# Rows turned two pieces ahead, and work moved between queues, in a fused attention and mixture-of-experts layer

**Trace summary.** The page is one execution under the profiler, slowest core; times in us unless marked ns, Lnnn a source line. Parts: engine busy times, 40 slices in busy tenths (PEclk is TensorE's granted clock), DMA queues, the critical chain, the costliest instruction groups (busy, mean ns, idle before and its releaser), DMA issues.

```text
span 510.6 us, 8600 instructions
## 1 busy us (share of the span) xinstructions
PE 436.1 (85%) x3223; PEld 212.8 (42%) x3223; DVE 292.8 (57%) x727; ACT 404.7 (79%) x499; POOL 145.7 (29%) x152
## 2 busy tenths in 40 slices
PE   1975889879999999899999999997999998899750
PEld 1875222223222323222122212225788886687630
DVE  6798694676534554522475542115778869556571
ACT  1468879878999989999989999998687788678420
POOL 6111000210060000058891432012233420028760
PEclk9998999999999999999999999999899999999895
DMA  7505911000010200014453021604576775764611
GB/s 196 172 22 182 401 39 20 6 8 12 12 54 1 72 6 7 10 35 156 195 227 115 24 71 51 208 6 129 157 246 217 240 242 198 241 226 124 239 57 41
DMA packets 24729, 59.53 MB, mean 117 GB/s; under 512 B 3512, under 2 KB 11112, under 8 KB 20848
## 3 DMA queue, kind: packets, MB, share of 16 engines
q0 software_dynamic: 6992, 37.75, 21.9%
q1 hardware_dynamic: 14480, 14.67, 9.9%
q10 hardware_dynamic: 3216, 6.55, 3.5%
HBM read 35.88 MB, written 20.99 MB: 111 GB/s over the span
## 4 chain that ended last, share of the span: by engine, by line
PE 32%; ACT 27%; issue 13%; POOL 6%; DVE 5%; DMA 0%; ACTq 0%; DVEq 0%; POOLq 0%
ACT probs L673 25%; PE pv L1415 8%; PE ring L1437 7%; PE pv L1453 6%; POOL y_got L588 6%; PE ring L1398 4%; PE misc L1217 3%; DVE probs L1186 1%; PE misc L1307 1%; PE misc L1316 1%; DMA y_got<-y_sorted,y_index 0%; ACT h_sb L695 0%; DVE h_lo L1175 0%; POOL w_parts L541 0%; ACT h_hi L700 0%
## 5 line engine op out<-in xcount | busy, mean ns | idle before, releaser
L673 ACT ACTIVATE probs<-ring 128x1024 f32<-128x1024 f32 (+10 forms) x316 | 270.4, 1024 | 21.7 <-PE ring L1398 20.9
L1415 PE MATMUL pv<-probs,v_op 128*32 128x512 f32 (+11 forms) x1376 | 158.6, 533 | 9.5 <-DVE probs L1186 8.3
L1398 PE MATMUL ring<-q_op,k_op 64*128 64x512 bf16 (+11 forms) x688 | 107.2, 348 | 13.6 <-ACT probs L673 6.5
L1186 DVE TENSOR_TENSOR probs<-probs,mask 128x400 f32<-128x400 f32 (+11 forms) x76 | 46.2, 629 | 73.3 <-ACT probs L673 73.0
L1398 PEld LDWEIGHTS ring<-q_op,k_op 64*128 64x128 bf16 x688 | 27.0, 93 | 143.4 <-ACT probs L673 123.6
L1175 DVE TENSOR_TENSOR h_lo<-h_sb,h_hi 128x1024 fp32r<-128x1024 f32 x42 | 51.1, 1219 | 17.5 <-ACT h_hi L700 17.5
L513 POOL DMA_INDIRECT x_sorted<-xn,slots x24 | 24.6, 1025 | 123.5 <-DVE slots L1075 117.1
L1453 PE MATMUL pv<-h_hi,w_parts 128*128 128x512 f32 x160 | 53.8, 397 | 0.0
L1415 PEld LDWEIGHTS pv<-probs,v_op 128*32 128x32 f32 x1376 | 27.9, 108 | 53.7 <-issue 38.0
L700 ACT CAST h_hi<-h_sb 128x1024 fp32r<-128x1024 f32 x42 | 44.1, 1050 | 1.3
L695 ACT ACTIVATE h_sb<-ring,b_of 128x512 f32<-128x512 f32 x52 | 32.9, 683 | 14.6 <-PE ring L1437 13.3
(11 more groups left out here) (199 smaller groups left out, 479.9 us busy)
## 6 DMA issues: line engine op xcount, KB each, us to landing
w_dram<-w_out POOLq DMA_DIRECT2D x8, 1024.0 KB, 4.2
w_parts<-w_dram POOLq DMA_DIRECT2D x8, 1024.0 KB, 5.4
x_sorted<-o_sb ACTq DMA_DIRECT2D x1, 6400.0 KB, 22.5
raw<-in_L_ffn_w_dram SPq DMA_DIRECT2D x16, 256.0 KB, 4.4
y_sorted<-y_rows SPq DMA_DIRECT2D x13, 256.0 KB, 5.6
sums<-o_sb SPq DMA_DIRECT2D x128, 16.0 KB
xnT<-gates_dram SPq DMA_DIRECT2D x8, 256.0 KB, 3.6
x_sb<-_attn_hidden_states_dram SPq DMA_DIRECT2D x4, 256.0 KB, 3.6
```

The source lines that it names most:

```text
L673: nc.scalar.activation(to, of, ACT.Exp).then_inc(ring_drained, 1)
L1186: nc.vector.tensor_tensor(p_cols, p_cols, mask[:, kt:kt + 1, m0:m0 + c1 - c0].to_broadcast([P, G, c1 - c0]), ALU.min).then_inc(masked, 1)
L1398: ins = nc.tensor.matmul(to, k_op[rows, 2 * g + c, P * kt:P * kt + P], q_op[rows, u % 2, c, c0:QB], start=True, stop=True, tile_position=( ...
L1415: ins = nc.tensor.matmul(pv[32 * k:32 * k + 32, c0:QB], v_op[:, kt, col:col + 32], probs[:, n % 3, k, c0:QB], start=(kt == 0), stop=(kt == ...
```

**Timings so far.**

- median of 3 runs: 511.92 us (510.97 to 513.36)
- profiled execution, its own time: 512.29 us
- its span: 510.6 us
- mean granted TensorE clock: 0.976
- PE busy: 436.1 us (85%)
- ACT busy: 404.7 us (79%)
- DVE busy: 292.8 us (57%)
- POOL busy: 145.7 us (29%)

**Task.**

```python
def _allowed_mask(T):                      # CHUNK_FRAMES = 100, LOOKAHEAD_FRAMES = 50
    pos = jnp.arange(T)
    chunk = pos // CHUNK_FRAMES
    return (chunk[None, :] <= chunk[:, None]) | (pos[None, :] <= pos[:, None] + LOOKAHEAD_FRAMES)

# attention: q, k, v of layernorm(x), 16 heads of 8
scores = jnp.einsum('bqhd,bkhd->bhqk', q, k)
attn = jax.nn.softmax(jnp.where(allowed[None, None, :, :], scores, neg), axis=-1)
out = jnp.einsum('bhqk,bkhd->bqhd', attn, v).reshape(B, T, D)
x = x + out @ Wo + bo

# experts: on layernorm(x), E = 8, top 2, F = 512
probs = jax.nn.softmax(jnp.einsum('bsd,ed->bse', x, gate_w), axis=-1)
topk_probs, topk_idx = jax.lax.top_k(probs, 2)
oh = jax.nn.one_hot(topk_idx, 8, dtype=x.dtype)
h = jax.nn.gelu(jnp.einsum('bsd,fed,bske->bskf', x, w1, oh) + jnp.take(b1, topk_idx, axis=0))
y = jnp.einsum('bskf,def,bske->bskd', h, w2, oh) + jnp.take(b2, topk_idx, axis=0)
x = x + jnp.sum(y * topk_probs[..., None], axis=-2)
```

**Change tried.** The turn of rows 1 moves into the last attention unit, and pass m turns rows m+2 instead of m+1, with the split on VectorE moved alike. In the first pass the values of the last two attention steps go ahead of the second half of the first layer. The weight loads of the last two passes (19 and 20) move from behind the eighth gather to behind the fifth and the eighth. The stores of the first three blocks move from GpSimd to ScalarE, behind its other work. Four of the last unit's eight moves of head sums go from SyncE to ScalarE, ahead of its first Gelu, and the normalisation waits for both. GpSimd's loop that loads rows and weights is not touched.

```diff
@@ at_step, top level
 at_step(FIRST_STEP[-1] + 6, "rows_turn", 0)
+at_step(FIRST_STEP[-1] + 9, "rows_turn", 1)
...
+LATE_PARTS = {(0, 1, 0): N_PASS - 2, (0, 1, 3): N_PASS - 1}
@@ misc_order
-        if 0 < m + 1 < N_SORTED and m >= 0:
-            yield "rows_turn", m + 1
+        if 0 <= m < N_SORTED - 2:
+            yield "rows_turn", m + 2
@@ SyncE
-                        for k in range(G):
+                        for k in range(G) if a < len(UNITS) - 1 else (0, 1):
@@ GpSimd
-            def send_out(b):
-                pool.wait_ge(out_ready, b + 1)
-                tiles = slice(TB * b, TB * b + TB)
-                nc.gpsimd.dma_start(out.rearrange("a (i p) d -> p (a i) d", p=P)[:, tiles, :], x_sb[:, tiles, :]
-                                    ).then_inc(out_sent, 16)
...
                                                      ).then_inc(y_fetched[b], 16)
-                if b == 0:
-                    load_parts(N_PASS - 2)
-                    load_parts(N_PASS - 1)
-                if b == 1:
-                    send_out(0)
-            send_out(1)
-            send_out(2)
-            pool.wait_ge(out_sent, 16 * (NB - 1))
+                        if (b, k, i) in LATE_PARTS:
+                            load_parts(LATE_PARTS[b, k, i])
@@ ScalarE
+                if m == 0:
+                    act.wait_ge(o_copied, len(UNITS))
+                    for k in (2, 3):
+                        to = HD * (G * UNITS[-1][1] + k)
+                        for r in range(2):
+                            of = 32 * k + HD * r
+                            nc.scalar.dma_start(sums[to:to + HD, r, :], o_sb[of:of + HD, (len(UNITS) - 1) % 2, :]
+                                                ).then_inc(last_moved, 16)
...
+            for b in range(NB - 1):
+                act.wait_ge(out_ready, b + 1)
+                tiles = slice(TB * b, TB * b + TB)
+                nc.scalar.dma_start(out.rearrange("a (i p) d -> p (a i) d", p=P)[:, tiles, :], x_sb[:, tiles, :]
+                                    ).then_inc(out_sent, 16)
+            act.wait_ge(out_sent, 16 * (NB - 1))
@@ VectorE, "normalise"
-                            dve.wait_ge(o_moved[b], 16 * 2 * G * (NG // 2) * (a + 1))
+                            dve.wait_ge(o_moved[b], 16 * 2 * G * (NG // 2) * (a + 1) - (16 * G if a == NB - 1 and b == 1 else 0))
+                        if a == NB - 1:
+                            dve.wait_ge(last_moved, 16 * G)
@@ VectorE, loop
-                if 0 <= m < N_SORTED - 1:
-                    split_rows(m + 1)
+                if 0 <= m < N_SORTED - 2:
+                    split_rows(m + 2)
@@ TensorE, loop
-                if 0 <= m < N_PASS:
-                    first(m, 1)
                 if n == 0:
                     weights(7, EARLY_W)
...
                 for done in values_at(n):
                     values(done)
-                if 0 <= m < N_SORTED - 1:
-                    side("rows_turn", m + 1)
+                if 0 <= m < N_PASS:
+                    first(m, 1)
+                if 0 <= m < N_SORTED - 2:
+                    side("rows_turn", m + 2)
                 if 0 <= m - EXPERT_LAG < N_PASS:
                     second(m - EXPERT_LAG)
```

More of the change, by code:

```diff
@@ L373, in build_layer @@
         rows_sent = [sem(f"rows_sent{b}") for b in range(NB - 1)]
+        last_moved = sem("last_moved")
         w_stored = [sem(f"w_stored{b}") for b in range(2)]
```

**Predicted.** The prediction took TensorE to bound the expert passes, about 6.4 us a pass. Its terms summed as 512 + 30 + 6 - 3 - 4 - 2 = 539 us, range 521 to 553.

**After the run.** The kernel now needs 10.0% more time.

The changed kernel takes 563.31 us (562.4 to 563.82), the kernel before 511.89 us: ratio 1.100, 95% interval 1.097 to 1.103. It is 51 us slower, and the prediction had 27 us, with a range that ended at 553.

The account below looks back on a forecast made before the run.

Parts of the forecast that it names:

- waits at the turn, passes 2 to 10: In each of passes 2 to 10 TensorE stalls about 3.3 us for rows loaded behind weights: 30 us lost.
- slow clock behind the waits: Matmuls after the stalls run slower; half the loss seen after a 1.82 us gap, in nine passes: 6 us lost.
- start of the passes, with the slow matmuls of pass 2: Start gaps and slow matmuls behind them shrink, though four ScalarE moves delay its first Gelu: 3 us gained.
- gaps of the middle passes: Gaps of the middle passes vanish in the new stalls: 4 us gained.
- gathers and end: Weights between gathers end pass 19's 4.08 us wait, but gathers set the end; stores off GpSimd give 2 us.
- the case that the rows are in time: Strongest other side: rows land before TensorE ends the first layer, only the gains are left, about 503 us.

**Why the prediction named the right cause and was still wrong by half.**

**The main cause.** Turning rows m+2 in pass m makes TensorE want them 3.2 us after the second layer that lets GpSimd load weights m+2, and GpSimd issues those rows behind these weights. TensorE waits 3.6 to 4.6 us in each of passes 2 to 10, 38.0 us in all, and after each wait it works at half its clock until the second layer is nearly over. Passes 2 to 10 grew by 61.1 us, while the whole kernel grew by 51. With the row loads one place earlier in GpSimd's program and the turn still two ahead, the kernel takes 502.5 us where the changed one takes 563.3. With the turn put back to one ahead it takes 506.0. The prediction named this wait, its place and its cause; it had the terms for the wait and for the clock too small, and the smaller ones wrong too.

| term | predicted us | measured us |
|---|---|---|
| waits at the turn, passes 2 to 10 | 30 | 38.0 |
| slow clock behind the waits | 6 | about 25 (2.75 a pass) |
| start of the passes, with the slow matmuls of pass 2 | -3 | -0.1 (+1.5 and -1.6) |
| gaps of the middle passes | -4 | -2.7 |
| gathers and end | -2 | -9.1 |
| all | +27 | +51 |

(The first two measured terms make 63 us and passes 2 to 10 grew by 61.1, since the 1.6 us of slow matmuls that pass 2 had before are counted with the start.)

**The wait was mis-sized.** The prediction put it at 3.3 us a pass: weights landing 5.4 us after their issue, and 0.8 us more for the rows. The rows landed 7.3 us after the issue of the weights (372.83 to 380.12), and the wait was 4.5 us. The 5.4 us came from the direct loads of the last passes. The trace of the kernel before had both figures for the indirect loads that matter here, issue to landing (minimum, median, maximum), first for weights and then for rows:

```profile
DMA to landing us min/median/max: 5.1/6.3/7.6
```

```profile
DMA to landing us min/median/max: 5.8/6.0/7.3
```

With 1.25 us between the two issues, rows landing 7.3 us behind the weights' issue could be read from there. The queue alone is 2.3 us of the wait: with the two loads exchanged, a row load lands in 3.7 us and not 6.0, and the kernel takes 509.8 us. The Trainium skill, "DMA: Bandwidth & Descriptors", section "Two DMAs through the same engine are not ordered", says that within one queue of one DMA engine descriptors start in order; the 6.0 against 3.7 us agree with it.

**The clock was mis-sized most.** The prediction added 6 us in all, half of what one 1.8 us gap had cost, for nine passes. After each wait of about 4.5 us the turn took 1.09 us and not 0.44, at a granted clock of 0.50, and the second layer 4.9 us and not 2.74, at 0.54; over seven passes the granted clock was 0.75, a mix of 2.4 and 1.2 GHz, where it had been 1.00, and TensorE was busy 19.2 us longer with the same matmuls, 2.75 us a pass. With 36 spare matmuls ahead of each turn the clock stayed at 1.00 and seven passes took 80.0 us instead of 95.8, although the rows landed a little later still. The Trainium skill, "TensorE: Matmul & The Clock Gate", section "What's actually happening", says that the throttled clock is the default and activity releases it; the run with spare matmuls agrees.

**The start gained nothing.** The prediction counted a gain of 3 us. Pass 2 began 1.5 us later, counted from pass 0, and that used up the 1.6 us of slow matmuls behind the old gap of 1.82 us. Two causes of the delay overlap. The first is ScalarE: it now waits for the copy of the head sums and then issues four moves, which hold its queue for 3.49 us (347.42 to 350.91), so its first Gelu began at 352.24 and not at 347.59. With the turn put back to one ahead, so that no rows are late, pass 2 still began 2.6 us later than before (361.72 - 344.69 against 357.91 - 343.47), and pass 3 1.0 us later (368.12 - 344.69 against 365.87 - 343.47); the chain that ended last ran through the four moves there, but no run changes the moves alone. The second is the turn: with it alone two ahead, pass 2 began 2.0 us later (361.21 - 344.75), as TensorE waited 3.55 us for rows 2 in pass 0, a wait that the prediction did not have.

**The end was mis-sized.** The prediction gave 2 us to the stores. The tail behind the last gather shrank from 16.9 to 8.6 us; with the stores alone back on GpSimd it is 11.35 us again from the last store to the end, instead of 3.1, and the kernel takes 571.8 us instead of 563.3. Why GpSimd's stores end the kernel so late stays open.

**What held.** The weights between the gathers ended the 4.08 us wait of pass 19 (the first layers of the last passes now start every 5.44 us without one), and it moved the end by under 1 us, since the chain runs through the gathers: 37.5 us before, 36.7 after.

**What was luck.** The prediction said 503 us for the case that the rows are in time, and the kernel with earlier row loads took 502.5. But its terms were not these: against the kernel before, that run lost 0.8 us from pass 0 to pass 3, gained 2.2 us from there to the first gather, and gained 9.1 us from there to the end, where the prediction had gains of 3, 4 and 2 us. The errors cancel nearly.

**What to carry to other kernels.**

Before a use is pulled forward, look at where its load is issued: which wait stands ahead of it in the issuing engine's program, and which bytes stand ahead of it in the queue. A load that had a whole period of slack can close a loop with the work it feeds, and then its full latency is paid in every period; issue the small, urgent load ahead of the large one. A repeated wait of TensorE should be priced with the slow clock behind it, here 2.75 us of slower work behind each wait of about 4.2 us.

**What was not expected of the hardware.**

- A span ended 11.3 to 11.4 us after the last store was issued in the three kernels whose block stores GpSimd issued, and 3.0 to 3.1 us in the five that had them on ScalarE; moving only the stores moved it.
- Two gaps of the same length cost differently. In the kernel before, 1.76 us of idle TensorE ahead of pass 1 left the granted clock at 1.00 and the 12 matmuls behind it at 3.01 us; 1.82 us ahead of pass 2 were followed by the same matmuls in 4.30 us at 0.66. A wait of 3.6 to 4.6 us was followed by 2.8 us of extra time in every one of nine passes.
- Issuing four small moves (16 KB each) held ScalarE's queue for 3.49 us, about 0.87 us each; SyncE's other four took 2.62 us.
